# A graph network's row gathers issued without a bound for their indices

**Trace summary.** The page is one execution under the profiler, slowest core; times in us unless marked ns, Lnnn a source line. Parts: engine busy times, 40 slices in busy tenths (PEclk is TensorE's granted clock), DMA queues, the critical chain, the costliest instruction groups (busy, mean ns, idle before and its releaser), DMA issues.

```text
span 3235.8 us, 38619 instructions
## 1 busy us (share of the span) xinstructions
PE 2128.6 (66%) x12518; PEld 1347.3 (42%) x12518; DVE 1526.7 (47%) x2212; ACT 413.8 (13%) x1081; POOL 2216.3 (68%) x2221
## 2 busy tenths in 40 slices
PE   0588888788888666666565666666666666666664
PEld 0477777777777422222222222222222222222222
DVE  6898888888888312222222222222222222222223
ACT  4222222222222000000000000000000000000000
POOL 6755555555554377777777777777777777777773
PEclk9998989999989778888888878888888888888887
DMA  7655555655554233333333333333333333333332
GB/s 220 197 192 187 194 186 194 203 188 199 189 190 147 84 104 105 106 106 105 106 105 105 105 105 107 105 106 106 105 104 105 105 106 105 105 107 106 106 106 52
DMA packets 241502, 424.97 MB, mean 131 GB/s; under 512 B 77516, under 2 KB 172383, under 8 KB 241468
## 3 DMA queue, kind: packets, MB, share of 16 engines
q0 software_dynamic: 109760, 302.51, 31.4%
q1 hardware_dynamic: 117596, 109.21, 10.9%
q10 hardware_dynamic: 14112, 12.85, 1.2%
HBM read 480.05 MB, written 12.87 MB: 152 GB/s over the span
## 4 chain that ended last, share of the span: by engine, by line
POOL 43%; DVE 25%; issue 15%; PE 6%; DMA 5%; DVEq 3%; POOLq 1%; ACT 1%; ACTq 0%
POOL arena L558 42%; DVE chunk_max L1119 16%; DMA arena<-x_d,src_t 4%; PE segA L700 3%; PE segB L700 2%; DVE max_w L1126 2%; DVEq L946 2%; DVE chunk_max L1122 1%; DVEq L1074 1%; DVE stats L1144 1%; POOLq L500 1%; DMA aggT<-dst_split_in,aggT 1%; DVE z L1161 1%; ACT std L798 1%; POOL arena L544 0%
## 5 line engine op out<-in xcount | busy, mean ns | idle before, releaser
L558 POOL DMA_INDIRECT arena<-x_d,src_t x1568 | 1619.3, 1033 | 542.2 <-issue 455.1
L700 PE MATMUL segB<-arena,onehot 128*32 128x256 f32 x1568 | 510.2, 484 | 413.4 <-DMA arena<-x_d,src_t 413.0
L700 PE MATMUL segA<-arena,onehot 128*32 128x256 f32 x1568 | 470.5, 454 | 366.4 <-DMA arena<-x_d,src_t 366.1
L1119 DVE TENSOR_REDUCE chunk_max<-arena 128x768 f32<-128x6144 f32 x49 | 534.6, 10910 | 3.6
L544 POOL DMA_INDIRECT arena<-attr_in,ell_idx x392 | 412.5, 1052 | 152.9 <-issue 112.0
L700 PEld LDWEIGHTS segB<-arena,onehot 128*32 128x32 f32 x1568 | 192.7, 133 | 694.1 <-DMA arena<-x_d,src_t 393.2
L700 PEld LDWEIGHTS segA<-arena,onehot 128*32 128x32 f32 x1568 | 181.3, 126 | 625.3 <-DMA arena<-x_d,src_t 432.6
L1191 DVE TENSOR_TENSOR x2b<-zb,arena 128x256 f32<-128x256 f32 x49 | 20.8, 424 | 785.3 <-PE zb L741 785.3
L798 ACT ACTIVATE std<-mv,eps_col 128x1 f32<-128x1 f32 x196 | 57.7, 294 | 1548.4 <-DVE mv L1146 1548.4
L1180 DVE TENSOR_TENSOR z<-hidA,arena 128x512 f32<-128x512 f32 x49 | 33.9, 692 | 331.5 <-PE hidA L727 331.5
L667 PE MATMUL zb<-w0b,hT 128*128 128x256 f32 x784 | 179.2, 382 | 9.7 <-ACT hT L830 9.7
(11 more groups left out here) (153 smaller groups left out, 2966.1 us busy)
## 6 DMA issues: line engine op xcount, KB each, us to landing
arena<-attr_in SPq DMA_DIRECT2D x98, 768.0 KB, 6.0
arena<-x_d,src_t POOLq DMA_INDIRECT x1568, 2.8
arena<-attr_in,ell_idx POOLq DMA_INDIRECT x392, 5.7
xT_b<-xT_in SPq DMA_DIRECT2D x49, 128.0 KB, 5.6
xn_b<-x_in SPq DMA_DIRECT2D x49, 128.0 KB, 5.9
x_d<-out_b ACTq DMA_DIRECT2D x49, 128.0 KB, 5.2
xn_b<-x_d SPq DMA_DIRECT2D x49, 128.0 KB, 2.3
y_out_d<-out_b ACTq DMA_DIRECT2D x49, 128.0 KB, 1.8
```

The lines of the kernel that those rows point to most:

```text
L558: pool.indirect_dma_start(gath[g][:, c, :], None, x1_d, bass.IndirectOffsetOnAxis(ap=src_t[s.par][:, g * COLS + c:g * COLS + c + 1], axis= ...
L700: mm = pe.matmul(seg[half][q * WIN:(q + 1) * WIN, 0:D], onehot[s.par][:, g * COLS + c, :], gath[g][:, c, :], start=(c == 0), stop=(c == CO ...
L1119: red(chunk_max[:, :, :], ell[s.par].rearrange("p (j k f) -> p j f k", k=CHUNK, f=EF), AX.X, ALU.max).then_inc(ell_used, 1)
```

**Timings so far.**

| | us |
|---|---|
| median of 3 runs | 3229.09 (3228.73 to 3232.61) |
| the profiled execution: span | 3235.8 |
| GpSimd busy (POOL) | 2216.3, 68% |
| TensorE busy (PE) | 2128.6, 66% |
| VectorE busy (DVE) | 1526.7, 47% |
| ScalarE busy (ACT) | 413.8, 13% |
| indirect gathers of the second layer (L558), 1568 of them: busy | 1619.3 |
| idle before them | 542.2 |

**Reference program.**

```python
# layer 1 (edge sums, maxima, means; then an MLP on every node), residual, layernorm
x = _layernorm(x + layer0(x, edge_attr_96, ...))
# layer 2
msgs = v[src] * edge_weight[:, None]                 # v = x: 6250 x 256, f32
agg  = jax.ops.segment_sum(msgs, dst, num_segments=v.shape[0])
h = agg + epsilon * v
h = jax.nn.relu(_layer_norm(h @ w1.T + b1, g1, beta1))
h = jax.nn.relu(_layer_norm(h @ w2.T + b2, g2, beta2))
x = _layernorm(x + h)
```

**Modification.** The 1568 gathers of the second layer are issued without `bounds_check` and without `oob_is_err=False`. The helper that waits for the buffer and lowers the register `bound` is still called, at the same place, but the gathers no longer read what it returns. Indices, rows, destinations and semaphores are the same. The indirect DMAs of the first layer and of the setup keep their bounds.

```diff
@@ -553,12 +553,11 @@
                 pool.wait_ge(edge_in[s.par], s.uses * 48 + 48)
                 for g in range(GROUPS):
 
-                    last_row = wait_for_bound(msg_ps, (s.i - 1) * GROUPS + g + 1, NP - 1)
+                    wait_for_bound(msg_ps, (s.i - 1) * GROUPS + g + 1, NP - 1)
                     for c in range(COLS):
                         pool.indirect_dma_start(gath[g][:, c, :], None, x1_d,
                                                 bass.IndirectOffsetOnAxis(
                                                     ap=src_t[s.par][:, g * COLS + c:g * COLS + c + 1], axis=0),
-                                                bounds_check=last_row, oob_is_err=False
                                                 ).then_inc(gath_in[g], 16)
```

More of the change, by code:

```diff
@@ L559, in phase2 @@
                                                 bass.IndirectOffsetOnAxis(
-                                                    ap=src_t[s.par][:, g * COLS + c:g * COLS + c + 1], axis=0),
-                                                bounds_check=last_row, oob_is_err=False
+                                                    ap=src_t[s.par][:, g * COLS + c:g * COLS + c + 1], axis=0)
                                                 ).then_inc(gath_in[g], 16)
```

**Forecast.** The prediction took GpSimd's descriptor making in the second layer to set the pace, with savings reaching the end almost whole. Its sum was 1568 x 0, leaving 3229 us; it forecast 3228 us, between 3155 and 3238.

**Outcome.** New time over old: 0.9738, so faster.

| | before | after |
|---|---|---|
| median, us | 3230.85 (4 runs, 3228.73 to 3233.51) | 3147.7 (4 runs, 3146.87 to 3148.5) |
| ratio | | 0.9738, 95% interval 0.9726 to 0.975 |
| span of the profiled execution, us | 3235.8 | 3146.7 |
| the 1568 gathers: busy, us | 1619.3 | 1528.7 |
| idle before them, us | 542.2 | 541.1 |

The kernel is 83.1 us faster, 2.6%, or 53 ns per gather. The time was saved where the change acts: the span loses 89.1 us, the gathers' own busy time 90.6 us, and their idle time 1.1 us. (Before, these gathers start at 1092.4 us of the span, not at about 1130 as the text above has it, and so take some 2097 us up to 3189.)

The account below looks back on a forecast made before the run.

Parts of the forecast that it names:

- no difference: Whole kernel: time stays at 3229 us without the second layer's bounds; chance 0.46 for the same.
- GpSimd's descriptor making sets the pace of the second layer: Second layer: a gather takes 1.009 us, the next starts 0.30 us later; 1568 gathers take some 2060 us.
- a saving per gather reaches the end almost whole: Second layer: TensorE, busy 66% of the span, could follow a somewhat shorter cadence; 10 ns per gather are 15.7 us.
- reading the bound from a register costs nothing visible: Setup's gathers with constant bound and second layer's with register bound both take 1.01 + 0.30 us.
- it makes no difference whether the indices pass the test against the bound: First layer's gathers leave rows out, yet take the same 1005 to 1009 ns.
- code of one fixed length: GpSimd's gathers: comparison inside fixed-length code, perhaps run with a wide default bound when none is given; saving 0.
- The rival: Second-layer gathers: another path leaves the comparison out, saving 1 to 4% of 1.01 us each, 16 to 63 us; faster: 0.40.
- The way to slower: Second-layer gathers: error-reporting bound or unhidden register moves; 20 ns more per gather give 3260 us; chance of slower 0.14.

Follow-up runs that it names:

- four forms side by side: Changed kernel, from the fifth step each group's four gathers: no bound, NP - 1 with error, NP - 1 leaving rows out, 0 leaving rows out; 3194.62 us.

**Why the prediction was wrong.**

The prediction gave 3228 us, between 3155 and 3238, and expected no difference; the kernel took 3147.7 us. The main cause of the 83 us: an indirect gather that carries a bound takes GpSimd 49 ns longer than one that carries none (1009 against 960 ns at the median), which makes 77 us, for the second layer is 1568 such gathers, issued back to back, at the pace that sets the end. Putting a constant bound back, and nothing else, gave the time before back (3238.19 against 3237.21 us, ratio 1.0004).

- That GpSimd's descriptor making sets the pace of the second layer, and that a saving per gather reaches the end almost whole: right. 1568 gathers lost 90.6 us of busy time in the profiled pair, and the span fell by 89.1 us. The gap from one gather to the next was 0.30 us in both, without exception. TensorE had idled for gathers and had room.
- That reading the bound from a register costs nothing visible: right. With a constant bound, moved into a register ahead of each gather, the gather took the same 1009 ns.
- That it makes no difference whether the indices pass the test against the bound: right, and now shown directly. With a bound of 0, past which nearly all rows are left out, a gather took the same 1009 ns.
- The step that failed is the next one: from "the outcome of the test changes nothing" to "the test costs nothing", by way of code of one fixed length that would run with a wide default bound when none is given. The sum was 1568 x 0. In its place the runs show 1568 times 49 ns: 960 ns without a bound, 1009 with one. Every gather in the trace before carried a bound, be it a constant or in a register, with or without rows left out, so they agreed because none lacked what was to be priced. They were no control for leaving it off. I said that no row shows a gather without a bound, and still gave "no difference" the largest chance.
- The rival, that a gather without a bound takes another path that leaves the comparison out, had the right direction and a size too small: 1 to 4% of the gather, 16 to 63 us, where the measured cost is 49 of 1009 ns, 4.9%, or 77 us by the medians and 83 us of the timed runs. No row stood behind its size. Nor is it a comparison per index: with half the rows, 64, gathers with and without a bound were 54 ns apart, so it is paid once per instruction. The low end of the range, 3155 us, missed the time by 7 us.
- The way to slower (a missing bound replaced by a checked one that reports errors, at 20 ns more) did not come about. With the error form of the bound a gather did take 1028 ns, 19 more than with rows left out; that the guess of 20 ns came so close is luck, since no row stood behind it.

What stays open: what GpSimd leaves out when there is no bound, for no run looks inside an instruction, and why a gather without a bound took 970 ns, 39 less than one with it, where the forms stood side by side in one kernel. Open in part is the rest of the profiled gain over 1568 x 49 = 76.8 us. About 10 of these 13.8 us lie where a gather starts while a large VectorE operation runs: the gathers' excess over the median fell there from 25.0 to about 15 us. In the kernel before the middle one of them started 0.66 us into the operation, after the change 0.96 us, closer to its end. That the shorter step moved the meeting is likely, and not shown. With that operation and its fellow left out in both kernels the distance was 80.5 us, against 83.1 with them; how much of a timed run's gain comes from the meetings is smaller than these runs can tell.

**What to carry to other kernels.**

Where GpSimd issues indirect DMAs back to back and each is short, price the instruction and not its rows: a bound that the data can't exceed is worth about 50 ns for each of them, and it is safe to drop only where the indices are known to be in range, as those of `src` are here; a list that marks rows to be skipped by an index past the end needs it. When a cost is argued away because several kinds of an instruction take the same time, ask first whether any of them lacks the thing. A cheap way to price a variant is to put the forms on lines of their own in one kernel and read their medians from one trace. It prices roughly: done so, the bound came out at 39 ns instead of 49, and the error form, alone, was never timed. For the kernel's time, look also at how far the gathers lie above their medians, which was between 11.5 and 44 us in sum in these runs.

**What the runs showed of the hardware.**

An indirect gather's time on GpSimd hardly depends on its rows: without a bound 908 ns for 64 and 960 for 128 rows of 1 KB; with one 1009 ns in the kernel before, at the median, whether for 128 rows of 1 KB, of 1792 bytes or of 3 KB (in the last many are left out). Between two of them stand 0.30 us more. If that held past 128 rows, fewer and fuller gathers would be worth much more than smaller ones; that wasn't tried.

VectorE holds up a gather that starts while it computes from two tiles in SBUF, the core's on-chip memory. The kernel before, in order of time, VectorE and then GpSimd (start us, us):

```profile
2035.57 1.23 DVE L1093 TENSOR_TENSOR onehot<-dloc,iota_f 128x1024 f32<-128x1024 f32 x1
```

```profile
2035.93 1.75 POOL L558 DMA_INDIRECT arena<-x_d,src_t  x1 [0.30 <-issue]
```

And in another step:

```profile
2506.72 1.23 DVE L1093 TENSOR_TENSOR onehot<-dloc,iota_f 128x1024 f32<-128x1024 f32 x1
```

```profile
2507.19 1.64 POOL L558 DMA_INDIRECT arena<-x_d,src_t  x1 [0.30 <-issue]
```

The gathers start 0.36 and 0.47 us after the operation, and both end 2.11 us after its start. It is as if each began its 1.01 us only 1.10 us into the operation's 1.23. So it is in the kernel before with all 46 gathers that start in the first 1.09 us of this operation, over the 49 steps; the two that start later in it take their ordinary time. How long a gather is held hangs on where in the operation it starts, and this moves the excess over the medians from run to run. With half the rows the middle one started 0.32 us into the operation, and these gathers' excess was about 31 us. With four forms side by side 31 of 48 started in its last 0.09 us, and were not held. And with the large operations left out the excess of the whole layer fell from 37.2 to 12.7 us, in the kernel with the bound. The kernel after has the same with a gather of 0.96 us, which starts 0.97 us into the operation and so is held for 0.13 us, and ends 2.06 us after the operation's start:

```profile
2038.60 1.23 DVE L1092 TENSOR_TENSOR onehot<-dloc,iota_f 128x1024 f32<-128x1024 f32 x1
```

```profile
2039.57 1.09 POOL L558 DMA_INDIRECT arena<-x_d,src_t  x1 [0.30 <-issue]
```

The Trainium skill, page "SBUF — State Buffer", section "Who interferes with whom", says that a VectorE instruction with two SBUF inputs contends with a GpSimd instruction that reads SBUF, and that whichever comes second waits for the first to end. By that rule, the trace agrees for a gather that comes second: it reads its indices from SBUF, and is held until about 0.12 us before the operation's end. It does not agree for an operation that comes second. In the kernel before 47 of the 49 operations started while a gather was under way, and none took more than 1.226 us (ns min/median/max):

```profile
L1093 DVE TENSOR_TENSOR onehot<-dloc,iota_f x49: 1225/1226/1226, 1090.0 to 3148.9; 128x1024 f32<-128x1024 f32 x49
```

Only in the kernel after were two of them longer, 1.28 and 1.29 us; in each a gather started 0.03 to 0.04 us behind the operation, and was not held.

The same section infers that such an operation leaves descriptor generation alone; here the measurement decides, and the gathers that started inside one were up to 1.05 us longer in the kernel before.
